# A two-layer decoder: one accumulator per group for the dense experts, and a table that places each expert in the next group's turns

### What is the reference?

```python
x2 = _layernorm(src, ln2_g, ln2_b)
sel = jax.nn.sigmoid(x2 @ sel_w)
scores, idx = jax.lax.top_k(sel, K)                      # K = 4 of E = 32
gate = (jax.nn.one_hot(idx, E, dtype=sel.dtype) * scores[..., None]).sum(-2)
h = jax.nn.relu(jnp.einsum('bsd,edh->bseh', x2, keys))   # all 32 experts, for every token
moe_out = jnp.einsum('bseh,ehd,bse->bsd', h, values, gate)
return src + moe_out
...
x = _layernorm(x + _L1_ffn_ref(...), axis=-1)            # the output
```

### What was edited?

`acc` becomes four times as large, one part for each group, addressed by the loop's register. The empty steps in the experts go away, and `alternate` takes a table, `EXPERTS_AT`, with the number of steps in each of the 30 turns: one each in turns 0 to 20, then two and one by turns, 35 in all (33 steps, the layer norm over `acc`, and the last step of ScalarE, which issues the store). With this table turns 0 to 24 hold 27 of the 33 steps and turns 25 to 28 the other six; on VectorE the layer norm over `acc` comes at the end of turn 29, behind the routing. A share of a turn comes behind each stream's stage; where the stages are cut into single VectorE steps, it comes at the turn's end. The wait for the store ahead of the second layer norm goes, and a wait for the last group's sums comes ahead of the gates.

```diff
-def alternate(make, beside=None):
-    def along(stages):
-        for _ in range(stages if beside is not None else 0):
-            next(beside, None)
-    going = [make(s) for s in range(STREAMS)]
+def alternate(make, beside=None, plan=None):
+    going, turn = [make(s) for s in range(STREAMS)], 0
     while going:
-        turns, stepped = list(going), 0
+        turns, stepped = list(going), False
+        steps = (0 if beside is None else 2) if plan is None else plan[turn]
+        first = min(steps, 1) if turn in LN_TURNS else steps - steps // 2
+        shares = [first, steps - first]
         while turns:
             m = turns.pop(0)
             got = next(m, "over")
             if got == "step":
                 turns.append(m)
-                stepped = STREAMS
+                stepped = True
                 continue
             if got == "over":
                 going.remove(m)
             if not stepped:
-                along(1)
-        along(stepped)
+                for _ in range(shares.pop(0)):
+                    next(beside, None)
+        for _ in range(sum(shares)):
+            next(beside, None)
+        turn += 1
...
-        acc = sb("acc", [P, GT, D])
+        acc = sb("acc", [P, GROUPS * GT, D])
...
-                if e % 2:
-                    yield
...
-                alternate(lambda s: pe_second(pe, g + 1, s), pe_moe(pe, g, *MOE_BANKS))
+                alternate(lambda s: pe_second(pe, g + 1, s), pe_moe(pe, g, *MOE_BANKS), EXPERTS_AT)
...
-                d.wait_ge(sem("out_done"), g * 16 + 16)
...
+            d.wait_ge(F1("acc_done"), g * E1 + 2)
             s_ = sel1[:, tl, 0:E1]
...
+            all_acc = acc[:, bass.ds(g * GT, GT), :]
+            def own_acc(t):
+                return acc[:, bass.ds(g * GT + t, 1), :].rearrange("p o d -> p (o d)")
...
-                        last = V.scalar_tensor_tensor(acc[:, t, :], PS[:, output[(e - 1) % n], t * D:(t + 1) * D],
-                                                      gate[:, t, e - 1:e], acc[:, t, :], ALU.mult, ALU.add)
+                        last = V.scalar_tensor_tensor(own_acc(t), PS[:, output[(e - 1) % n], t * D:(t + 1) * D],
+                                                      gate[:, t, e - 1:e], own_acc(t), ALU.mult, ALU.add)
...
-            run_all(*[dve_ln(ch, sem("fin_ready"), s, acc, acc) for s in range(STREAMS)])
+            run_all(*[dve_ln(ch, sem("fin_ready"), s, all_acc, all_acc) for s in range(STREAMS)])
...
+LN_TURNS = 0, 5, 15, 27
+EXPERTS_AT = 1, 1, 1, 1, 1, 1, 1, 1, 1, 1, 1, 1, 1, 1, 1, 1, 1, 1, 1, 1, 1, 2, 1, 2, 1, 2, 1, 2, 1, 2
```

More of the change, by code:

```diff
@@ L731, in act_moe @@
                 yield
-                if e % 2:
-                    yield
             yield
             a.wait_ge(sem("fin_ready"), g * 2 + 2)
-            a.dma_start(out_v[:, bass.ds(g * GT, GT), :], acc[:]).then_inc(sem("out_done"), 16)
+            a.dma_start(out_v[:, bass.ds(g * GT, GT), :], acc[:, bass.ds(g * GT, GT), :]).then_inc(sem("out_done"), 16)
         @block.scalar
@@ L773, in _ @@
             with a.Fori(0, GROUPS - 1) as g:
-                alternate(lambda s: act_second(a, g + 1, s), act_moe(a, g, MOE_BANKS[0]))
+                alternate(lambda s: act_second(a, g + 1, s), act_moe(a, g, MOE_BANKS[0]), EXPERTS_AT)
             run_all(act_moe(a, GROUPS - 1, LAST_BANKS[0]))
@@ L1035, in finish_rel @@
             def finish_rel(proj):
-                d.wait_ge(sem("out_done"), g * 16 + 16)
                 yield from ch.step(V.tensor_tensor(src2[:, tl, :], proj, x[:, tl, :], ALU.add))
                 yield from dve_ln(ch, R1("ln_ready"), s, src2, o, br["g2"], br["b2"])
-                yield from ch.step(V.tensor_tensor(acc[:, tl, :], x[:, tl, :], src2[:, tl, :], ALU.add))
+                yield from ch.step(V.tensor_tensor(acc[:, bass.ds(g * GT + ST * s, ST), :], x[:, tl, :], src2[:, tl, :], ALU.add))
             yield from dve_cross(d, ch, R1, use_cross(g, 1), s, finish_rel, rel=g)
@@ L1130, in _ @@
                 ch, cf = Chain(d, "v_chain_c", norms), Chain(d, "v_chain_f", norms)
-                alternate(lambda s: dve_second(d, ch, g + 1, s), dve_moe(d, cf, g, MOE_BANKS[1]))
+                alternate(lambda s: dve_second(d, ch, g + 1, s), dve_moe(d, cf, g, MOE_BANKS[1]), EXPERTS_AT)
                 assert norms.n == LN_SECOND + LN_MOE
```

### Where does the old version spend its time?

How to read it: one execution, slowest core, us unless ns; L and a number is a source line. 1 busy time by engine, 2 the same in 40 slices (tenths; PEclk the granted TensorE clock), 3 DMA queues, 4 the chain that set the end, 5 groups by cost and what they waited for, 6 DMA issues and landing times.

```text
span 1087.5 us, 16710 instructions
## 1 busy us (share of the span) xinstructions
PE 809.4 (74%) x5848; PEld 535.5 (49%) x5892; DVE 622.6 (57%) x1896; ACT 373.3 (34%) x722; POOL 169.0 (16%) x196
## 2 busy tenths in 40 slices
PE   4877787877477476785786985679687678697897
PEld 3554554545166244253554554456435455444575
DVE  5565555655022355646566586656577657568566
ACT  2524333252024052521253632244442126353232
POOL 0027063260736201001001001000101000100100
PEclk9999999999789698966898995699897589899699
DMA  9401010000374500530000260000081000032000
GB/s 332 170 23 30 0 39 1 20 1 0 107 230 115 203 31 2 207 102 0 1 2 1 97 212 11 1 0 2 1 268 50 2 1 1 1 138 94 10 1 11
DMA packets 43167, 68.50 MB, mean 63 GB/s; under 512 B 24348, under 2 KB 33306, under 8 KB 41947
## 3 DMA queue, kind: packets, MB, share of 16 engines
q1 hardware_dynamic: 35355, 65.79, 18.5%
q0 software_dynamic: 5632, 0.77, 0.5%
q10 hardware_dynamic: 2112, 1.05, 0.3%
HBM read 39.56 MB, written 39.26 MB: 72 GB/s over the span
## 4 chain that ended last, share of the span: by engine, by line
PE 53%; DVE 26%; issue 8%; ACT 5%; POOL 4%; DMA 3%; DVEq 0%; SPq 0%; POOLq 0%; ACTq 0%
PE PS L550 10%; PE PS L544 9%; PE PS L527 7%; DVE mx L930 4%; DVE work L931 4%; PE PS L425 3%; DVE acc L1063 3%; PE PS L410 3%; DVE work L928 3%; PE PS L419 2%; PE PS L390 2%; POOL rstd L1241 2%; PE PS L319 2%; PE PS L370 2%; ACT work L669 2%
## 5 line engine op out<-in xcount | busy, mean ns | idle before, releaser
L1063 DVE SCALAR_TENSOR_TENSOR acc<-PS,gate,acc 128x128 f32<-128x128 f32 x512 | 143.9, 343 | 130.1 <-PE PS L550 130.0
L550 PEld LDWEIGHTS PS<-late,land 128*128 128x128 f32 x1024 | 144.4, 207 | 105.1 <-issue 104.2
L527 PE MATMUL PS<-warm_b,ones_b 128*128 128x512 bf16 x476 | 152.0, 419 | 27.7 <-DMA yrows<-made_rows 17.5
L550 PE MATMUL PS<-late,land 128*128 128x128 f32 x1024 | 147.8, 291 | 30.2 <-DVE acc L1063 30.2
L544 PE MATMUL PS<-xT,late 128*128 128x512 f32 x256 | 153.3, 685 | 18.8 <-ACT land L730 13.6
L1241 POOL TENSOR_TENSOR rstd<-ve,half 128x2 f32<-128x2 f32 x64 | 43.8, 701 | 794.7 <-DVE ve L832 794.7
L730 ACT ACTIVATE land<-PS 128x512 f32<-128x512 f32 x128 | 77.0, 602 | 127.9 <-PE PS L544 127.8
L1248 POOL DMA_INDIRECT taken_rows<-tab,dest x96 | 93.8, 978 | 91.8 <-DVE dest L1003 64.1
L669 ACT ACTIVATE work<-work 128x1024 f32<-128x1024 f32 x48 | 51.0, 1064 | 143.3 <-DVE work L931 143.3
L419 PE MATMUL PS<-cst,work 128*128 128x128 f32 x384 | 55.8, 292 | 38.7 <-ACT work L669 38.7
L625 ACT ACTIVATE xT<-PS 128x256 f32<-128x256 f32 x48 | 18.5, 385 | 192.0 <-PE PS L319 192.0
(11 more groups left out here) (176 smaller groups left out, 1086.6 us busy)
## 6 DMA issues: line engine op xcount, KB each, us to landing
relbuf<-big SPq DMA_DIRECT2D x16, 1016.0 KB, 4.6
work<-in_w SPq DMA_DIRECT2D x24, 352.0 KB, 5.0
big<-relbuf SPq DMA_DIRECT2D x32, 256.0 KB, 4.1
made_rows<-yrows SPq DMA_DIRECT2D x4, 1536.0 KB, 16.1
yrows<-made_rows SPq DMA_DIRECT2D x8, 768.0 KB, 7.1
ctx<-in_ctxT SPq DMA_DIRECT2D x16, 256.0 KB
late<-taken_rows SPq DMA_DIRECT2D x8, 402.0 KB, 6.9
taken_rows<-yrows SPq DMA_DIRECT2D x2, 1536.0 KB, 7.6
```

The source lines that it names most:

```text
L527: mm(bank(bk), ones_b[:], warm_b[:], start=True, stop=True)
L550: last = mm(PS[:, output[(e - 1) % n], t * D:(t + 1) * D], he[:, (e - 1) % 2, t * P:(t + 1) * P], values[:, e - 1, :], start=True, stop=True)
L1063: last = V.scalar_tensor_tensor(acc[:, t, :], PS[:, output[(e - 1) % n], t * D:(t + 1) * D], gate[:, t, e - 1:e], acc[:, t, :], ALU.mult, ...
```

### How long did it take before?

| what | value |
|---|---|
| time, median of 3 runs (lowest, highest) | 1086.83 us (1080.36, 1094.02) |
| profiled execution: its own time, its span | 1089.28 us, 1087.5 us |
| busy share of the span: TensorE (PE), VectorE (DVE), ScalarE (ACT) | 74%, 57%, 34% |
| mean granted TensorE clock of the core, 1 being full speed | 0.874 |
| chain that ended last: PE, DVE, issue, ACT | 53%, 26%, 8%, 5% |
| of it, experts: L550, L544, L1063 | 10%, 9%, 3% |
| PE busy in the experts' matmuls, 128 experts: L544, L550 | 153.3 us, 147.8 us |

### What was expected?

VectorE's short steps were taken to make the chain in an iteration's last 20 us, TensorE perhaps the limit early. Per iteration -9.5 + 6 - 4 + 3.4 + 1 = about -3 us, -10 over three: 1076 us, range 1054 to 1098.

### Did it help?

The kernel now needs 2.5% more time.

The changed kernel takes 1117.82 us (median of 4 runs, 1110.76 to 1118.47) where the kernel before takes 1087.13 us: a ratio of 1.0254, 95% interval 1.021 to 1.0299, so it is slower. The profiled execution took 1117.41 us, with a span of 1115.6 us and a mean granted clock of 0.872; the engines' busy times are nearly those of before (TensorE 812.0 us, VectorE 623.0 us). The work is the same and lies otherwise.

A forecast was written before the change was run, and what follows sets the result against it.

The forecast's parts named there:

- Six steps leave the first 25 turns: Turns 0 to 24: six of 33 expert steps leave, 7.5 us less per iteration, at most perhaps 12; -9.5 in the sum.
- the 1.25 us behind the forecast: Cost of an expert's step where experts ran before: 40/32 us, from an iteration's 174 us against the first group's 134.
- They return at 1 us each: Turns 25 to 28: the six steps cost 1 us each, 6 us, since some stand between two stages of the chain.
- The late steps bring back the clock: Last 20 us of an iteration: TensorE's 12.1 us would be 6 us shorter at the full level; 4 counted.
- The layer norm over acc, 3.4 us an iteration: Behind the routing nothing hides it; it puts 3.4 us ahead of the next group's first instruction on VectorE.
- 1 us for addresses out of a register: Per iteration, 1 us added for addresses out of a register and a thinner start.
- The strongest other way: Early turns, one step each: TensorE falls to the lower level, 9 us an iteration, about 1104 us; chance of slower 0.09.

### Why was the prediction wrong?

Forecast were 1076 us, 1054 to 1098, and a gain; measured were 1117.82 us and a loss of 2.5%. The main cause: the change takes seven expert steps out of the first 21 turns of each iteration and puts six of them into turns 25 to 28, behind the attention's last scores (turn 23), where they lie between two stages of the chain that sets the time. The turns up to the last scores gave 27.2 us back over three iterations; the two stretches behind them, to the projection (turn 27) and from there to the routing's gates (turn 29), grew by 42 us, from 75.9 to 117.8 us. The layer norm over acc, now behind the routing, adds 13 us. In a kernel with no step behind turn 23, those two stretches were back at 45.2 and 33.3 us (42.6 and 33.3 before).

- *Six steps leave the first 25 turns, for 7.5 to 12 us an iteration, 9.5 in the sum.* Right in sum: 27.2 us in three iterations are 9.1 each. It isn't spread evenly: turns 5 to 15 gave 8.2 us of it, 2.7 us a step, turns 0 to 5 nothing, so that the 1.25 us behind the forecast are a mean and no turn's price.
- *They return at 1 us each, 6 us.* This is the step that failed. Together with the clock's gain the forecast had +2 us an iteration here; measured were +14.0. The reason given was that only some of the steps stand between two stages of the chain. From the last scores to the projection they all do: between the attention's matmuls the chain of waits holds expert work of 1.8 to 2.4 us each time, and this stretch grew by 7.2 us an iteration for four more additions and five more groups of an expert's second matmuls. In the kernel before TensorE was busy for only 12.1 of the last 20 us because it waited for the stage ahead, and a step put there delays the next stage. When the three steps of turns 27 and 28 were moved to turns 7, 10 and 13 (and the layer norm over acc to turn 28), the two stretches became 17.3 us shorter, 1.9 us for each of the nine, the wait described next included.
- *Waits from one engine's queue to another's*, for which the forecast put nothing. In turn 27 the experts' second matmuls wait for an addition that stands behind VectorE's whole layer norm, and the transposes for the routing stand behind them on TensorE. With the order in turns 27 and 28 alone changed (one addition ahead of the layer norm, TensorE's step behind the transposes), the stretch from the projection to the gates fell from 17.9 to 14.1 us and the time to 1106.91 us. The forecast counted busy time and didn't follow the order of the queues.
- *The late steps bring back the clock, -4 us.* Half right. The granted clock was 1.00 in the last 6.4 us ahead of the layer norm (840 to 846.4 us), where the kernel before had 0.53 (830 to 840 us); but TensorE then idled through the layer norm, and the routing ran at 0.50 as before. The gain is in the 14.0 us already. The Trainium skill's page "TensorE: Matmul & The Clock Gate", section "Part 1: The HAM clock gate", says that "the default state is throttled, and activity releases the throttle"; the trace agrees on both sides, 1.00 through the late steps (6.17 us of work in 6.4) and 0.50 behind 5.6 us with 0.85 us of work.
- *The layer norm over acc, 3.4 us an iteration.* Right at the boundary, 2.9 us each. Missed was the end: ScalarE waits for this layer norm to issue the store, so the last group's first Relu waits as well, and TensorE starts behind it at the lower level (0.50 from 1050 to 1056 us); the last group's part went from 63.0 to 70.2 us. With this move alone the time rose by 0.95% (0.58 to 1.31%).
- *1 us for addresses out of a register.* Nothing: with the buffers and the moved waits alone the ratio was 1.0001 (0.996 to 1.0041).
- *The strongest other way, the lower clock in thin early turns.* The other side came, and only a small part of it this way. In turns 5 to 15 the granted clock was 0.96 beside 0.97 before. In turns 0 to 5 it was 0.78, 0.72 and 0.66 in the three iterations, beside 0.89, 0.71 and 0.72, which may be part of why two steps fewer gave nothing back there. In turns 15 to 21 it was 0.80 beside 0.88 in the first iteration, and this took 4.6 us longer than in the second, at 0.91. With all of this the turns up to the last scores still became 27.2 us shorter.

Open is whether another table would gain. With the three steps of turns 27 and 28 moved to turns 7, 10 and 13, and the layer norm over acc one turn earlier, the kernel took 1109.34 us: turns 5 to 15 were as long again as before. With these steps in turns 1, 3 and 4 they cost 2.2 us each (1106.76 us). A table without late steps but with pairs in turns 17 and 19 took 1126.37 us: turns 15 to 21 took 48 us for eight steps where the kernel before takes 41.6, at a clock of 0.82 beside 0.88. The pattern of before has pairs in turns 0 and 15, beside layer norms; whether that is why it takes less for as many steps was not tried.

### What carries over to other kernels?

Idle time of an engine that waits inside a chain is no free room: work put there delays the next stage unless it ends before that stage's input comes, so price it at its full length (about 1.95 us a step here, where 1 us was forecast) and look for a real gap in the timeline. When work is interleaved by turns, follow each engine's queue across the turn: a matmul that waited for an addition behind another engine's layer norm held up the transposes behind it, and the same steps in another order took some 10 us less here. And look at what the last pass and the store's issuer wait for when a final step is moved late.

### What did the runs show of the hardware that was not expected?

In the changed kernel's first iteration the stretch of turns 15 to 21 took 42.9 us, in the two others 38.3 and 38.2, with the same instructions in the same order. The window of the first iteration, beside which the second has 26.71 us of TensorE in 38.33 us at a clock of 0.91:

```profile
581.34:624.28 42.94, 31.31 (x151) 17.45 (x152) 23.89 (x71) 18.11 (x35) 2.73 (x4) 0.80 0.23 74
```

The granted clock was 0.79 and 0.81 in the middle of the first (600 to 617 us), and 1.00 in the second iteration's (784 to 803 us). The difference of 4.6 us is TensorE's own busy time, and VectorE's and ScalarE's are nearly the same. So one stretch of a loop can come out with more or less of it at the lower level from one pass to the next; what decides it is not shown.
